# A window-attention pipeline with its stages issued in another order, and three operations cut finer

### Which function is being tuned?

```python
xn = layernorm(x)
# attention block
xi = rmsnorm(xn @ down_w + down_b, norm1_w)              # 1024 -> 512 features
for x_b, window, shift in ((xi[..., :256], 10, 5), (xi[..., 256:], 20, 10)):
    xw = roll(pad(x_b), -shift) cut into windows
    q, k, v = xw @ qkv_w + qkv_b                          # 8 heads of 32
    p = softmax(q * scale @ k.T + bias[rpb])              # inside a window
    o_b = (p @ v) @ pw + pb
xa = xn + concat(o_1, o_2) @ up_w + up_b
a = xa + gelu(rmsnorm(xa) @ ffn_w1 + ffn_b1) @ ffn_w2 + ffn_b2
# 8 experts, top 2 by a router
w = softmax(top2(silu(xn @ rw1 + rb1) @ rw2 + rb2))
m = xn + sum_e w[e] * (silu(xn @ ew1[e] + eb1[e]) @ ew2[e] + eb2[e])
out = x + a + m
```

### Which lines change?

Three edits. The loop over the stages of a step issues s4, s5 and s6 first and then s0 to s3. In s5 the copy of the AV output is done in two halves, and in s6 each of the four projection matmuls is an operation of its own, where two shared one. In the RMS norm behind the down projection, squares and their sums alternate chunk by chunk, with two chunks of the scratch per token block.

```diff
-                for nt in range(NNT):
+                def xi_sq(nt):
+                    sl = 1024 * (nt % 2)
                     for c in range(4):
-                        sq = SQ[:, 512 * c: 512 * c + 512]
+                        sq = SQ[:, sl + 512 * (c % 2): sl + 512 * (c % 2) + 512]
                         P.op("vector", (lambda c=c, nt=nt, sq=sq: v_.tensor_tensor(
                             sq, XI3[:, c, 512 * nt: 512 * nt + 512],
                             XI3[:, c, 512 * nt: 512 * nt + 512], ALU.mult)),
                             rd=[rXI], wr=[rSQ])
-                    for c in range(4):
-                        sq = SQ[:, 512 * c: 512 * c + 512]
                         P.op("tensor", (lambda c=c, sq=sq: t_.matmul(
                             PS[0:1, 0:512], CS["onesb"][:, 0:1], sq,
                             start=(c == 0), stop=(c == 3))),
                             rd=[rSQ, rCS["onesb"]], wr=[rPS])
...
+                for nt in range(NNT):
+                    xi_sq(nt)
+                    xi_norm(nt)
...
-                        P.op("scalar", (lambda: s_.copy(
-                            AVS[:, 240 * p2: 240 * p2 + 2 * nj], PE2s[:, 0:2, 0:nj])),
-                            rd=[rPEa], wr=[rAVS[p2]])
+                        for b2 in range(2):
+                            P.op("scalar", (lambda b2=b2: s_.copy(
+                                AVS[:, 240 * p2 + nj * b2: 240 * p2 + nj * b2 + nj],
+                                PE2[:, 128 * b2: 128 * b2 + nj])),
+                                rd=[rPEa], wr=[rAVS[p2]])
...
-                            blds = [
-                                (lambda kc=kc, mc=mc, pcol=pcol: t_.matmul(
...
-                                for kc in range(2)]
-                            P.op("tensor", blds, rd=[rWPJ, rAVS[p2]], wr=[rpe])
+                            for kc in range(2):
+                                P.op("tensor", (lambda kc=kc, mc=mc, pcol=pcol:
+                                     t_.matmul(
...
+                                    rd=[rWPJ, rAVS[p2]], wr=[rpe])
...
-                        for sidx in range(NSTG):
+                        for sidx in (4, 5, 6, 0, 1, 2, 3):
                             t = step - sidx
                             if 0 <= t < 17:
                                 stages[t][sidx]()
```

More of the change, by code:

```diff
@@ L582, in build_nc @@
                             rd=[rSQ, rCS["onesb"]], wr=[rPS])
-                    P.op("scalar", (lambda: s_.activation(
-                        RSTD[0:1, :], PS[0:1, 0:512], AF.Ln,
+                    P.op("scalar", (lambda nt=nt: s_.activation(
+                        RSTD[0:1, 0:512], PS[0:1, 0:512], AF.Ln,
                         bias=CS["epsc"][0:1, 1:2], scale=1.0 / 512)),
@@ L587, in build_nc @@
                     P.op("scalar", (lambda: s_.activation(
-                        RSTD[0:1, :], RSTD[0:1, :], AF.Exp, scale=-0.5)),
+                        RSTD[0:1, 0:512], RSTD[0:1, 0:512], AF.Exp, scale=-0.5)),
                         rd=[rRSTD], wr=[rRSTD])
@@ L593, in build_nc, with xi_norm @@
                         rd=[rRSTD, rCS["onesf"]], wr=[rPC])
+                def xi_norm(nt):
                     for c in range(4):
@@ L695, in s6 @@
                             rpe = rPEa if mc == 0 else rPEb
-                            blds = [
-                                (lambda kc=kc, mc=mc, pcol=pcol: t_.matmul(
[L698 to L702, removed]
-                                for kc in range(2)]
-                            P.op("tensor", blds, rd=[rWPJ, rAVS[p2]], wr=[rpe])
+                            for kc in range(2):
+                                P.op("tensor", (lambda kc=kc, mc=mc, pcol=pcol:
+                                     t_.matmul(
+                                         PE2[0:128, pcol: pcol + nj],
+                                         WPJ[:, 256 * kc + 128 * mc:
+                                             256 * kc + 128 * mc + 128],
+                                         AVS[:, 240 * p2 + nj * kc:
+                                             240 * p2 + nj * kc + nj],
+                                         start=(kc == 0), stop=(kc == 1))),
+                                    rd=[rWPJ, rAVS[p2]], wr=[rpe])
                             for (plo, wdt, ucol) in out_map:
```

### Where does the old version spend its time?

One profiled execution on the slowest core, in us unless ns is written; L12 is line 12 of the kernel. 1 busy time (PEld: TensorE's weight loads), 2 busy tenths in 40 slices (PEclk: granted clock), 3 DMA queues, 4 the chain that ended last, 5 costly groups with the idle time before them and its releaser, 6 DMA issues.

```text
span 2942.5 us, 30342 instructions; the slowest of 8 cores (2926.8 to 2942.5 us)
## 1 busy us (share of the span) xinstructions
PE 2557.7 (87%) x11344; PEld 1118.6 (38%) x11344; DVE 559.1 (19%) x699; ACT 627.9 (21%) x966; POOL 61.6 (2%) x80
## 2 busy tenths in 40 slices
PE   3665666566796978999999999999999999999999
PEld 1221332332242333444444444444444444444443
DVE  6012761763204100001001001100100100110001
ACT  2232233231110111211221221121122122112222
POOL 0000000000000010000000000000000000000000
PEclk9986555556796989999999999999999999999999
DMA  5220000005100029007007006005105204303011
GB/s 132 29 45 0 1 1 1 1 1 86 29 1 0 1 28 145 1 1 115 0 1 113 2 1 101 14 1 90 26 1 79 36 1 67 49 1 57 30 44 43
DMA packets 65621, 100.92 MB, mean 34 GB/s; under 512 B 4819, under 2 KB 40148, under 8 KB 65484
## 3 DMA queue, kind: packets, MB, share of 16 engines
q0 software_dynamic: 58080, 80.78, 18.6%
q1 hardware_dynamic: 7404, 18.20, 1.9%
HBM read 171.36 MB, written 8.39 MB: 61 GB/s over the span
## 4 chain that ended last, share of the span: by engine, by line
PE 84%; issue 6%; DVE 5%; DMA 2%; ACT 2%; SPq 0%; another core or an unknown queue 0%; DVEq 0%; POOL 0%; ACTq 0%; POOLq 0%
PE PF L1104 31%; PE PF L1085 29%; PE PF L993 4%; PE PF L968 4%; PE PBF L667 3%; PE PF L682 3%; PE PF L381 2%; DMA WE<-e2w 1%; PE PBF L910 1%; PE PF L624 1%; PE PF L556 1%; DVE H L957 1%; PE PF L736 1%; PE PF L888 1%; PE PF L697 1%
## 5 line engine op out<-in xcount | busy, mean ns | idle before, releaser
L1104 PE MATMUL PF<-WE,EHS 128*128 128x512 bf16 x4096 | 917.7, 380 | 30.0 <-DMA WE<-e2w 11.1
L1085 PE MATMUL PF<-XN,WE 128*128 128x512 bf16 x4096 | 892.2, 380 | 14.1 <-DMA WE<-e1w 14.1
L1092 ACT ACTIVATE EHS<-PF,c_eb1c 128x512 bf16<-128x512 f32 x512 | 352.1, 688 | 1348.4 <-PE PF L1085 1348.4
L1104 PEld LDWEIGHTS PF<-WE,EHS 128*128 128x128 bf16 x4096 | 389.5, 98 | 545.8 <-issue 100.6
L1085 PEld LDWEIGHTS PF<-XN,WE 128*128 128x128 bf16 x4096 | 400.4, 98 | 500.4 <-issue 19.6
L1122 DVE SCALAR_TENSOR_TENSOR S<-PF,WTM,S 128x1024 bf16<-128x1024 f32 x128 | 164.3, 1283 | 1688.1 <-PE PF L1104 1469.1
L667 PE MATMUL PBF<-c_idb,E 120*120 120x120 bf16 (+1 forms) x288 | 91.3, 317 | 52.7 <-DVE E L661 15.1
L968 PE MATMUL PF<-H,WF 128*128 128x512 bf16 x512 | 121.3, 402 | 6.8 <-ACT MID L975 6.8
L993 PE MATMUL PF<-WF,MID 128*128 128x512 bf16 x512 | 116.0, 379 | 3.9 <-ACT MID L975 3.9
L682 PE MATMUL PF<-PTS,VT 120*32 120x120 bf16 x272 | 70.9, 261 | 36.5 <-ACT UPIN L707 1.0
L667 PEld LDWEIGHTS PBF<-c_idb,E 120*120 120x120 bf16 (+1 forms) x288 | 48.6, 169 | 93.2 <-issue 90.7
(11 more groups left out here) (129 smaller groups left out, 974.3 us busy)
## 6 DMA issues: line engine op xcount, KB each, us to landing
WE<-e1w POOLq DMA_DIRECT2D x32, 1024.0 KB, 40.6
WE<-e2w POOLq DMA_DIRECT2D x32, 1024.0 KB, 20.2
XST<-x SPq DMA_DIRECT2D x16, 512.0 KB, 3.7
out<-OST SPq DMA_DIRECT2D x16, 512.0 KB, 2.6
WF<-f1w POOLq DMA_DIRECT2D x1, 4096.0 KB, 30.8
WF<-f2w POOLq DMA_DIRECT2D x1, 4096.0 KB, 54.7
WR<-r1w POOLq DMA_DIRECT2D x1, 2048.0 KB, 17.4
WDOWN<-dw POOLq DMA_DIRECT2D x1, 1024.0 KB, 12.8
```

What stands on the lines that cost most here:

```text
L1085: (lambda m=m, nt=nt, k=k, ps=ps, slot=slot: t_.matmul(ps[:, 0:512], WE13[slot][:, k, 128 * m: 128 * m + 128], XN3[:, k, 512 * nt: 512 * n ...
L1092: P.op("scalar", (lambda e=e, m=m, ps=ps: s_.activation(EHS3[:, m, 0:512], ps[:, 0:512], AF.Silu, bias=CS["eb1c"][:, 16 * e + m: 16 * e + ...
L1104: lambda k=k, h2=h2, tcl=tcl, e=e, PEx=PEx: t_.matmul(PEx[0:128, 512 * h2: 512 * h2 + 512], EHS3[:, k, 128 * tcl: 128 * tcl + 128], WE23[: ...
```

### How fast was the old version?

| what | value |
|---|---|
| time, two runs | 2942.65 and 3335.0 us (median 3138.82) |
| profiled execution | 2944.04 us |
| its span, slowest core | 2942.5 us (cores 2926.8 to 2942.5) |
| PE busy | 2557.7 us (87%) |
| DVE busy | 559.1 us (19%) |
| ACT busy | 627.9 us (21%) |
| 305 to 475 us, most of branch 0: PE / DVE / ACT busy | 106.17 / 99.62 / 51.36 us of 170 |
| granted TensorE clock, 305 to 475 us | 0.50 |

### What was predicted before the run?

TensorE at half clock was taken to bound the attention loop. Order 160, finer cuts 31 and squares 3 sum to 194 us on 2942.65 us, at most 5 less; predicted 3133 us, between 3085 and 3200.

### Did it help?

Slower: a run takes 6.7% more time than it did.

The changed kernel takes 1.0671 times the time of the kernel before, with a 95% interval of 1.0657 to 1.0684: 3139.4 to 3141.3 us against 2940.4 to 2943.3 us. (The plain medians, 3187.77 and 2943.06 us, hold executions in which one die ran at a lower clock; they are left out here.) The profiled execution has a span of 3138.2 us, 195.7 us more than before.

What follows compares the result with a forecast made beforehand.

Steps and rivals of the forecast that it cites:

- the order: Attention loop: moving transposes, AV products and projection ahead of the scores makes TensorE and VectorE alternate, costing 160 us.
- the finer cuts: Split copy and projection matmuls in the attention loop, 31 us, with alternating squares and sums in the RMS norm, 3 us.
- at most 5 less where the pipe fills: Deduction from the summed loss of 194 us for the filling of the pipeline: at most 5 us.
- The term for a step: Attention loop: TensorE would go on at about 387.1 instead of 380.76 us, 6.4 us more for each step.
- The number of steps: Attention loop: the added wait holds for some 12.5 steps of a branch, 25 x 6.4 = 160 us.
- The finer cuts of s5 and s6: Each attention step: two copies add 0.3 us, separate projection matmuls 0.6 us; 34 x 0.9 = 31 us.
- Squares and sums alternating: RMS norm: alternating squares with sums costs an estimated 3 us.
- The strongest way to the other side: VectorE's 2.9 us idle and four buffers of Z and E absorb the order: 2975 us; chance within 2% 0.04.

### Why was the prediction right, and where its terms were off?

**Direction, mechanism and size.** The prediction said slower, 3133 us, with a range of 3085 to 3200 us. The changed kernel took 3139.4 to 3141.3 us, a ratio of 1.067 to the kernel before. The prediction named the cause, that TensorE and VectorE would take turns instead of overlapping, and the runs bear it out. The step that failed is a count: how many steps of the loop pay the new wait. It was put at 12.5 a branch without a working; the order cost what 13 full steps a branch cost (below). That the sum of 194 us lies so near to 195.7 is partly luck: the order was forecast 7 us too low (160 against 167.1) and the finer cuts 4.5 us too high (34 against 29.5). The "at most 5 less where the pipe fills" was not needed.

**The main cause.** It is the order of the stages: with the transposes, the products with v and the projection (s4, s5, s6) issued ahead of the scores (s0), the transposes that follow the scores of tile T on TensorE belong to tile T-3, and their input E, the finished softmax, is the last thing that VectorE makes in that step, behind its read of the scores of tile T. TensorE waits about 6.4 us in each of 14 steps of a branch, 185.6 us in all, where it had waited 15.1 us, and a step of the changed kernel takes 16.3 us in place of 9.05. The new order put alone into the kernel before cost 167.1 us of the 195.7; the finer cuts with the old order cost 29.5. And with TensorE's and ScalarE's new order kept, but VectorE's sum, reciprocal and product issued ahead of its read of the scores, the span went down from 3138.2 to 2967.9 us.

What stands behind it is that VectorE executes in the order of issue. In the changed kernel the sum of tile T-3 starts at 409.44 us, although nothing that it needs is missing: its exponential had run from 388.77 to 389.77 us (the one that starts at 405.10 us is that of tile T-2), and VectorE sat idle for 10.27 us up to 406.04 us, when it took the scores, the instruction issued ahead of the sum. With the sum, reciprocal and product issued ahead of that read, TensorE's wait for E fell from 185.6 to 15.2 us. The Trainium skill says of this, on the page "TensorE: Matmul & The Clock Gate", section "Architectural detail: the array is 16× 32×32, not 1× 128×128", that ScalarE's and VectorE's queues are strict FIFO; for VectorE the trace agrees, with those 10.27 us.

**The term for a step.** The prediction took 6.4 us from two rows of the kernel before: where TensorE went on, and where E was finished. Measured were waits of 6.36 us, and a step of 15.47 us with the order alone (9.05 + 6.4 = 15.45). This is the strength of such a sum: the durations of the old trace stay valid, since the change moves instructions and doesn't touch them.

**The number of steps.** This is the term that was mis-sized: 12.5 steps of 6.4 us in each branch, 160 us, were forecast; with the order alone 167.1 us were measured, as much as 26 steps of 6.4 us, 13 a branch. TensorE waits for E in 14 steps of each branch, but 14 full steps, 28 x 6.4 = 179 us, would be too many: in two of the 14 the kernel before had waited too (3.75 and 1.25 us in the first branch, 3.61 and 1.22 in the second). The wait for E as a whole grew from 15.1 to 185.2 us, by 170.1, and that for VectorE's read of the scores shrank from 14.4 to 10.0. From the start of the first tile's E to that of the 14th one are 110.95 us before and 195.43 with the order alone: 13 steps, 84.5 us more, 6.5 for each. The first two of them cost 5.1 and 8.2 us, since while the pipeline fills the kernel before did not run at 9.05 us a step: its first E started at 320.16, 326.18 and 332.20 us, and at 321.00, 332.14 and 346.34 us with the order alone.

**The finer cuts of s5 and s6.** Forecast were 0.9 us a step, 31 us in all; with the cuts alone (the old order of stages) the step grew by 0.87 us and the span by 29.5 us. The two halves of the copy take 0.27 us each in place of one of 0.36, and TensorE waits 0.25 us longer for them. The four matmuls take 1.17 us in place of 0.56, for the second of each pair now waits by a semaphore for the first to end. The Trainium skill ("TensorE: Matmul & The Clock Gate", section "The cost: per-tile semaphore tail") puts an increment at about 26 ns; for two more increments that would be an estimated 0.05 us. The trace shows 0.61 us, so it is the wait, not the increment, that costs.

**Squares and sums alternating.** An estimate of 3 us, which was too large: the q, k, v projections start 0.2 us later than before. In each of the last three token blocks the stretch from the first square to the logarithm grew by about 0.2 us (in the last 268.54 to 273.79 us after, 268.49 to 273.53 before). Each square now waits for the sum before it, but each sum starts after its own square instead of after all four, and that gives back most of what the alternation takes. In the first block the stretch is shorter by 0.4 us, 231.84 to 236.47 us against 231.81 to 236.85; there the granted clock was 0.87 in place of 0.69, so that this gain need not be one of the alternation. No run has this change alone.

**The strongest way to the other side.** The prediction had named 2975 us, for the case that VectorE's idle time and the four buffers each of Z (scores) and E absorbed the order. The buffers were not what was short. A spare buffer lets an engine write ahead; it doesn't let it pass an earlier instruction of its own queue. In the kernel with VectorE's sum, reciprocal and product issued first, with the same buffers, E was ready 3.6 us ahead of the transposes (388.35 against 391.98 us) and the span was 2967.9 us.

### What carries over to other kernels?

When stages of a software pipeline are issued in another order, draw the cycle through the in-order queues: follow from one engine's instruction to what it releases, then down the other engine's queue to what that releases, and count how many steps the way takes until it comes back. A producer's output should be issued on its engine ahead of the instruction that waits for the consumer's newest result; here three instructions moved on VectorE were worth 170.3 us. And on a critical in-order engine, matmuls that accumulate into one bank belong in one operation with one increment: split, with a wait between them, two pairs cost 0.61 us per step.

### What did the hardware show that was not expected?

TensorE's idle time in the loops grew by 170 us, and that cost nothing in its clock. The loops ran at a granted clock of 0.50 (1.2 GHz) before as well, though TensorE was busy 106.17 of 170 us there. The stages behind kept their length: from the first up projection to the first expert matmul 404.9 us before and 404.7 after. The lower mean clock of the slowest core (0.871 against 0.895) comes from the longer stretch at the lower level, and explains none of the loss: 2942.5 us at 0.895 and 195.7 us more at 0.50 give a mean of 0.870.

The two effects added almost exactly: 167.1 and 29.5 us measured apart, 195.7 us together.
